# Two attention layers on one core: GpSimd sums eight chunks of the exponentials in heads 4 to 7, where it summed seven

**Profile.** How to read it: one execution, slowest core, us unless ns; L and a number is a source line. 1 busy time by engine, 2 the same in 40 slices (tenths; PEclk the granted TensorE clock), 3 DMA queues, 4 the chain that set the end, 5 groups by cost and what they waited for, 6 DMA issues and landing times.

```text
span 601.3 us, 12767 instructions
## 1 busy us (share of the span) xinstructions
PE 561.1 (93%) x4210; PEld 341.2 (57%) x4210; DVE 448.1 (75%) x774; ACT 346.5 (58%) x664; POOL 459.8 (76%) x226
## 2 busy tenths in 40 slices
PE   3979999999999999899997999899999999999995
PEld 3645544566665565466664566456666556555454
DVE  4387897777778898777786688878777788887534
ACT  2614565765566555856664555675566555666681
POOL 1603888987887878987887687889788887989891
PEclk9998988999999999999998899899999999999999
DMA  7431223123333421233331332312233532233002
GB/s 295 104 82 28 54 54 70 37 72 72 71 71 115 91 61 28 64 89 72 71 72 58 89 72 64 77 47 56 60 72 72 140 72 53 68 103 78 19 19 89
DMA packets 25236, 44.80 MB, mean 75 GB/s; under 512 B 5968, under 2 KB 16208, under 8 KB 25168
## 3 DMA queue, kind: packets, MB, share of 16 engines
q1 hardware_dynamic: 25168, 43.94, 29.2%
HBM read 4.33 MB, written 2.10 MB: 11 GB/s over the span
## 4 chain that ended last, share of the span: by engine, by line
PE 69%; DVE 16%; issue 5%; ACT 3%; POOL 2%; DMA 1%; DVEq 0%; SPq 0%; POOLq 0%; ACTq 0%
PE score_t L849 18%; PE acc L890 17%; PE score_q L866 16%; PE misc L918 10%; DVE max_part L643 8%; PE acc L907 5%; DVE rden L663 4%; POOL psums L492 2%; ACT probs L589 2%; DVE qk L723 1%; DVE xs L685 1%; DMA bs<-in_bias 1%; DVE acc L671 1%; PE score_t L918 1%; ACT ws_hi L566 1%
## 5 line engine op out<-in xcount | busy, mean ns | idle before, releaser
L643 DVE TENSOR_REDUCE max_part<-score_q 128x1 f32<-128x512 f32 x512 | 329.4, 678 | 111.5 <-PE score_q L866 109.2
L589 ACT ACTIVATE probs<-score_t 128x512 f32<-128x512 f32 x496 | 280.4, 597 | 200.5 <-PE score_t L849 185.4
L492 POOL TENSOR_TENSOR psums<-psums,probs 128x1024 f32<-128x1024 f32 x148 | 352.6, 2382 | 15.8 <-ACT probs L589 0.9
L866 PE MATMUL score_q<-k_stack,q_stack 96*128 96x512 f32 x512 | 209.2, 423 | 15.6 <-DVE max_part L643 14.9
L849 PE MATMUL score_t<-q_stack,k_stack 97*128 97x512 f32 x496 | 215.2, 436 | 7.1 <-ACT probs L589 4.2
L492 POOL TENSOR_TENSOR psums<-probs 128x1024 f32<-128x1024 f32 x32 | 76.4, 2387 | 92.7 <-ACT probs L589 92.1
L849 PEld LDWEIGHTS score_t<-q_stack,k_stack 97*128 97x128 f32 x496 | 94.3, 191 | 83.9 <-issue 37.2
L890 PE MATMUL acc<-probs,v_now 128*32 128x256 f32 x2048 | 139.9, 391 | 0.0
L866 PEld LDWEIGHTS score_q<-k_stack,q_stack 96*128 96x128 f32 x512 | 99.0, 194 | 51.6 <-DVE max_part L643 33.8
L890 PEld LDWEIGHTS acc<-probs,v_now 128*32 128x32 f32 x2048 | 54.2, 110 | 65.8 <-issue 38.0
L663 DVE RECIPROCAL rden<-acc 128x128 f32<-128x128 f32 x62 | 58.5, 947 | 11.6 <-PE acc L907 11.6
(11 more groups left out here) (116 smaller groups left out, 394.0 us busy)
## 6 DMA issues: line engine op xcount, KB each, us to landing
q_stack<-qk_hi SPq DMA_DIRECT2D x64, 128.0 KB, 2.3
k_stack<-qk_hi SPq DMA_DIRECT2D x64, 128.0 KB, 2.3
attn<-head_out SPq DMA_DIRECT2D x124, 64.0 KB, 2.0
q_stack<-qk SPq DMA_DIRECT2D x32, 128.0 KB, 2.3
k_stack<-qk SPq DMA_DIRECT2D x32, 128.0 KB, 2.4
v_now<-v_next SPq DMA_DIRECT2D x6, 512.0 KB, 2.9
xs<-in_x SPq DMA_DIRECT2D x4, 512.0 KB, 6.9
probs<-in_w SPq DMA_DIRECT2D x4, 512.0 KB, 7.2
```

The costliest lines, as they stand in the source:

```text
L492: nc.gpsimd.tensor_tensor(total, probs[:, 0, :] if a == 1 else total, probs[:, a, :], ALU.add).then_inc(sum_done, 1)
L589: nc.scalar.activation(probs[:, c, HALF * u:HALF * u + HALF], score_bank(i, h, c, u)[:, :], ACT.Exp, scale=SCALE).then_inc(exp_done, 1)
L643: nc.vector.tensor_reduce(max_part[:, h % 2, k:k + 1], score_q[(UNITS * h + k) % MAXBANKS][:, :], AX_X, ALU.max, negate=True).then_inc(max ...
L866: nc.tensor.matmul(score_q[g % MAXBANKS][:, :], q_stack[0:PARTS, slot, P * c:P * c + P], k_stack[0:PARTS, slot, HALF * u:HALF * u + HALF], ...
```

**Timings so far.**

| what | value |
|---|---|
| median of three runs | 600.41 us |
| the profiled execution | 603.07 us, its span 601.3 us |
| mean granted TensorE clock | 0.979 |
| PE busy | 561.1 us (93%) |
| POOL busy | 459.8 us (76%) |
| DVE busy | 448.1 us (75%) |
| ACT busy | 346.5 us (58%) |

**Reference program.**

```
# one layer, one image; xf: [256, 1024] after the group norm
q, k, v = split(W_qkv @ xf + b_qkv)          # each [8 heads, 32, 1024]
scores  = einsum('hct,hcs->hts', q, k) / sqrt(32)
attn    = softmax(scores, axis=-1)           # over s, 1024 positions
out     = einsum('hts,hcs->hct', attn, v)    # [256, 1024]
x       = x + W_p @ out + b_p
```

**Modification.** One list of constants. In the first three passes, heads 4 to 7 have seven additions on POOL instead of six, which take in all eight chunks; the group of ones over chunk 7 is not issued in them, and the group over `psums` is the only one. The last pass is as it was.

```diff
-SUMS = [6, 6, 6, 4, 6, 6, 6, 6]
+SUMS = [6, 6, 6, 4, 7, 7, 7, 7]
 LAST_SUMS = [6, 6, 6, 5, 6, 5, 5, 3]
```

**After the run.** New time over old: 0.9952, so close to no change.

| | before | changed |
|---|---|---|
| median | 601.28 us (16 executions) | 598.12 us (16 executions) |
| lowest to highest | 599.9 to 603.83 | 594.69 to 602.57 |
| ratio of the times, 95% interval | | 0.9952 [0.9935, 0.9969] |
| the profiled execution, its span | 603.07, 601.3 us | 597.7, 595.6 us |
| mean granted TensorE clock in it | 0.979 | 0.978 |

The change makes the kernel 3.2 us faster by the medians, 0.5%. The two profiled executions are 5.4 us apart, more than the medians, so the traces alone would flatter the change.

What follows compares the result with a forecast made beforehand. PE was taken to bound the kernel where the change acts: 12 x 0.43 = 5.2 us saved, POOL's added sums off the chain, 0.3 us taken off, so 600.4 - 4.9 = 595.5 us, range 593.8 to 598.4.

Steps and rivals of the forecast that it cites:

- One group is worth 0.43 us, 12 make 5.2 us: Heads 4 to 7, first three passes: two groups of ones hold PE's chain 0.86 us; dropping one a head saves 5.2 us.
- POOL's 29 us stay off the chain, by a small margin: POOL's 12 added sums of 2.45 us end before PE wants them; 1.9 us are left in head 6.
- The rival: POOL's lateness grows, PE stands about 1 us before each of 12 groups: 12 us added, about 607 us; chance of slower 0.04.
- I take off 0.3 us for what DVE or a pass boundary absorbs: Allowance of 0.3 us off the 5.2 us gain from the groups of ones, leaving 4.9 us.

**Why the prediction was right in its mechanism and too large in its size.**

**The main cause.** The kernel is 3.2 us faster (601.28 to 598.12 us) because 12 groups of ones (PE's products of a chunk with a matrix of ones), 0.43 us each, left heads in which the chain runs from PE instruction to PE instruction: two of them held it for 0.86 us in a head, one holds it for 0.43. With the groups taken from PE and nothing added on POOL, so that chunk 7 is missing from those denominators, the kernel took 597.4 us against 601.4; with the sums added on POOL and nothing taken from PE, so that chunk 7 counts twice, it took 601.4 us against 601.4.

**"One group is worth 0.43 us, 12 make 5.2 us."** The unit was right. A mark is the transpose of a head's row maxima, which stands once a head at the same place in PE's order. In eleven of the twelve stretches from mark to mark that lost a group the trace shows 0.40 to 0.44 us less, 4.6 us in sum. The twelfth, across the boundary between the second and third passes, showed nothing in this pair of traces (23.17 us both); in the other kernels it lay anywhere from 22.05 to 24.94 us, so one group can't be read there.

**"POOL's 29 us stay off the chain, by a small margin."** It held, in one head by luck. I reckoned that head 6's seven sums would end 1.9 us before PE wants them, and in that head, in the second pass, the trace has 1.8 us by the chain (1.6 us to the start of PE's first matmul). But I read the second pass alone. In the first pass seven sums take 17.6 us and not 17.1, and PE's first matmul on them started 4.3, 2.3, 0.9 and 0.1 us after the last sum of heads 4, 5, 6 and 7: POOL's lateness did add up, and head 0, with six sums, came just in time to end it. In head 7 PE's weight load waited 0.22 us for the sum. It cost nothing: that stretch took 16.95 us, as it did with the groups taken from PE and POOL left as it was. The rival, that PE stands about 1 us before each group (607 us), did not come, though it was nearer than the prediction says.
The Trainium skill, page "SBUF — State Buffer", section "SBUF: two separate sides", says that PE and ACT never wait on another engine's access to that memory and that only VectorE and GpSimd share a pair of ports, which a VectorE instruction takes in its two-port modes or, against a GpSimd instruction that reads that memory, with two inputs from there. The trace agrees as far as it goes: with 28.5 us more on POOL the 512 reductions of the row maxima, which have one input, took 678 ns each before and after, and DVE was busy 448.1 and 448.3 us.

**"I take off 0.3 us for what DVE or a pass boundary absorbs."** This is the step that failed: the term was mis-sized, at 0.3 us where 2.0 us went missing (5.2 less 3.2), and the sum had no term for the granted clock, which took 1.0 us of them. The gain forecast was 4.9 us, and 3.2 came by the medians (2.9 by the means of all 40 and 28 executions that have their clocks on record). The clock is the missing term that could be measured. At a mean granted clock of 0.979 to 0.980 the spans are 600.1 and 595.7 us, 4.4 us apart (4.1 by a line through all executions). But the changed kernel runs at a lower clock more often: 0.9774 in the mean of 28 executions against 0.9803 in 40, and 10 of 28 at or below 0.974 against 2 of 40. Within either kernel a clock lower by 0.01 goes with a span 3.3 to 3.4 us longer, so 0.0029 is worth 1.0 us. The time outside the span rose from 1.80 to 2.05 us in the mean. Together: 4.1 less 1.0 less 0.25 is 2.9 us, as the means have it. From 5.2 to what is left at equal clock, 0.8 to 1.1 us are missing. The eleven stretches add up to 4.6 us, so about 0.6 of it can be the group at the boundary, which can't be read, and rounding; the remaining 0.2 to 0.5 us was not found. Equal mean clock does not fix where the drops fall, and a drop's price goes by its place.

The sum was built on one trace, and I took each stretch of that trace at the clock it happened to have. The stretch from head 2 to head 3 of the third pass, 118 matmuls that the change doesn't touch, took 18.1 us at a mean clock of 0.91 before and 20.6 us at 0.75 after. The next head made up 0.5 us of it, so this drop gives back 2.0 us in the traced execution; and the first pass, ahead of the first changed head, gave 2.6 us to it by luck.
The Trainium skill, page "TensorE: Matmul & The Clock Gate", section "What's actually happening", says that the default state is throttled and activity releases the throttle. The order of the rows agrees: the drop begins in a part of the head where PE is held up by DVE. In the changed kernel's trace by stretch (window, length, busy us and count of PE, PEld, DVE, ACT and POOL, then the granted clock, DMA share and GB/s), in the third pass, PE was busy 2.35 of 3.40 us while DVE was busy all of it; the clock was 0.85 in that stretch and 0.50 in the next. PE's wait is in the timeline under them:

```profile
369.50:372.90 3.40, 3.40 (x28) 1.92 (x26) 3.30 (x9) 2.15 (x4) 3.32 (x2) 1.00 0.13 30
372.90:376.30 3.40, 2.35 (x7) 1.06 (x5) 3.40 (x9) 1.96 (x4) 1.63 (x3) 0.85 0.02 5
376.30:379.70 3.40, 3.40 (x20) 1.76 (x20) 1.33 (x3) 1.04 (x2) 3.09 (x6) 0.50 0.30 71
```

```profile
374.33 0.50 PE L866 MATMUL score_q<-k_stack,q_stack 96*128 96x512 f32 x1 [0.86 <-DVE max_part L643]
```

That PE is held up is not enough for a drop, though. The same part of the same head, in the changed kernel and then in the one with head 7 back at six sums:

```profile
373.51:375.21 1.70, 0.74 (x2) 0.30 (x2) 1.70 (x6) 0.61 (x3) 0.21 (x1) 1.00 0.03 10
375.21:376.91 1.70, 1.65 (x10) 0.85 (x14) 1.70 (x6) 1.20 (x3) 1.26 (x4) 0.52 0.00 0
```

```profile
375.33:377.03 1.70, 0.74 (x2) 0.30 (x2) 1.70 (x6) 0.62 (x3) 0.22 (x1) 1.00 0.00 0
377.03:378.73 1.70, 1.66 (x18) 0.79 (x18) 1.70 (x6) 1.39 (x3) 1.26 (x4) 1.00 0.00 0
```

PE was busy 0.74 of 1.70 us in both, and only the first lost its clock.

**The range and the chances.** The range, 593.8 to 598.4 us, held the median of 598.12, at its upper end. The 600.4 us from which the forecast was reckoned was a median of three executions; the kernel before took 601.3 in sixteen, and the gain of 3.2 is counted from there (from 600.4 it would be 2.3). The chance of 0.86 on a gain over 0.5% was too high: the ratio is 0.9952, with an interval of 0.9935 to 0.9969 about that bound. A gain of 0.8% taken from one trace, in a kernel whose own executions spread over 4 us, did not carry that much certainty.

**What stays open.** Whether the lower clock is the change's doing in a way that could be foretold. POOL's sums alone don't bring it: with only the sums added the mean clock was 0.9800 in 11 executions, and the stretch from head 2 to head 3 of the third pass took 18.3 us; with only the groups taken from PE it took 20.6 us, as in the changed kernel. It is not just the amount of PE work: two kernels in which PE has nine groups fewer than before, one with head 7 back at six sums and one with all 12 groups gone and one more added for head 0 in each of the first three passes, took 597.9 and 601.3 us, at mean clocks of 0.981 (0.979 with its execution of 604.6 us) and 0.976. I tried two rules for the drop's place, by the time since the drop at the pass boundary and by POOL's lateness in head 7, and both forecast it wrongly. The eight traces do show that the drop is long (10.2 us) where it begins 10.2 to 10.3 us after the mark of head 2, short (3.4 us) where it begins after 10.7 to 11.0, and missing in two, with the same wait of PE for DVE ahead of it in all; why it begins where it does is not shown.

**What to carry to other kernels.**

Work that sits in an engine's unbroken chain is worth its full length, and moving it to an engine that gets 29 us busier costs nothing while each result still comes before it is wanted; read that margin in every head of every pass (here 1.6 us and more in the second pass, and 0.1 us in head 7 of the first), not from one pass and not from the busy share. Where a tuned kernel has stretches in which TensorE is held up, a gain under 1% should be forecast with a term for the clock, of either sign and as large as the gain: here small changes of the work lengthened, shortened or removed a drop in a head that they did not touch. To judge such a change, compare spans at the same mean clock over many executions, and differences between marks in stretches at full clock; the difference of two traces' spans is not enough (5.7 us here for a gain of 3.2).

**What the runs showed of the hardware that was not expected.**

- The same 118 matmuls and 31 DVE instructions, between the same two marks, took 17.0, 18.1 to 18.4 or 20.6 us, at mean granted clocks of 1.00, 0.91 and 0.75 (seven kernels, eight traces; the windows' edges take in 118 to 120 records). These are mixtures of the levels 2.4 GHz (1.00) and 1.2 GHz (0.50). A longer time there was in part made up in the next head: after 20.6 us it took 16.4 us, otherwise 16.9.
- The place of such a drop goes by the arrangement of the kernel more than by chance: the three traces with 12 groups gone all had 20.6 us there, though one of them had taken 6.6 us longer than the changed kernel's first trace in heads 1 to 3 of the first pass, at lower clocks, before it came there.
- With PE's amount of work the same (nine groups fewer than before), it mattered which heads had the groups: one group a pass, three in all, behind head 0 rather than behind head 7 made 3.4 us in the median (597.9 to 601.3), where the three groups themselves cost 1.3 us.
- The same wait of PE for DVE, 0.84 to 0.86 us at the same place of the third pass, stood in all eight traces; the clock dropped behind it in six and stayed at 1.00 in two.
